# Cross-attention with quantised keys, values and probabilities: one ring of score banks, ScalarE's loop written out, value chunks stored whole

## The chip, the cores and the metric

The kernel runs on one core of one Trainium2 chip. The metric is the device time of one execution in microseconds. The kernel before was timed in three runs, and one further execution was profiled; every duration below is from that profiled execution.

## The reference

A transformer block on x (16 x 100 x 256, so 1,600 queries) and a context of 16 x 1,444 x 256 (23,104 keys), all in float32. Cut to what matters:

```python
q = (layernorm(x) @ Wq + bq) * scale      # 16 heads of 16
k, v = split(ctx @ Wkv + bkv)
q, k = fq_sym(q, axis=-1), fq_sym(k, axis=-1)      # round to 127 steps of a row
v = fq_sym(v, axis=keys)                           # 127 steps of a column
attn = softmax(q @ k.T)                            # 16 x 1600 x 23104
attn = fq_unsigned(attn, axis=-1)                  # 255 steps of the row's maximum
x = x + (attn @ v) @ Wp + bp
x = x + moe_ffn(layernorm(x))                      # 8 low-rank experts, top 2
```

The probabilities are rounded to 255 steps of the maximum of their row, so each row's maximum must be known before its exponentials are taken, while the sum of the row is over exponentials that are not rounded.

## The kernel before, in words

**Prologue (to about 484 us, then to 708 us).** Keys and values are projected and quantised, and stored in HBM: keys turned and split into parts of bf16, values as float32. Then GpSimd multiplies the values by their inverse steps in nine chunks, with rounding to f16 (`vo`, L1064), and SyncE stores each (`store_vo`) as 128 x 16 rows of 640 B, one for each partition and head. Three buffers `vin` hold the loads, two buffers `vo` the results. Behind the chunks GpSimd writes constants of the last layer (L1072 to L1084), the rows of ones of the keys `K` and `KX` (L1091, L1092) and fills of `y` and `xh` (L1098, L1099). TensorE and VectorE take the maxima of the first block meanwhile.

**Main loop (708 to about 7,828 us).** It goes over 16 heads and in each over 4 blocks of 400 queries: 64 blocks. In a block the keys come as one tile of 128 (`KX`, with 64 duplicates made void) and three bodies (regions) of 60 tiles of 128 keys, 15 groups of 4 tiles. For each tile:

- TensorE multiplies keys by queries (L1522; the KX tile L1548) into one of `S2_RING` = 3 PSUM banks of 400 floats;
- ScalarE takes the exponential into `y` (L1197; the KX tile's into `yx`, L1181), which frees the bank (`exp_done`);
- GpSimd rounds a group of four at once into `xh` (f16, L1113; `xhx` L1108);
- TensorE adds up the unrounded `y` through a column of ones in float32 (L1492, one group later, `LAG_SUM`) and the rounded `xh` times the values `vwin` (L1502, two groups later, `LAG_PV`), all into one bank `ACC`. `y` and `xh` are rings of `YR` = 5 groups.

Beside this TensorE takes the *maximum jobs* of the block to come: 78 in a block, 1 or 2 in a group (12 groups hold one, 33 hold two), each two matmuls of 489 columns (L1433), read by VectorE's tensor_reduce (L1306). Near the end of a block VectorE makes of them three bf16 parts of the row maximum (`maxima`, L1312 to L1326), TensorE turns them (L1445), ScalarE copies them (`mT`, L1157) and SyncE writes them as three further rows of the queries `QT` (`load_m`, L377). After the loop's start the results of a block are taken from `ACC` by `acc_s` (L1188), turned (L1484) and scaled (`outputs`). The last block has the same jobs, whose maxima serve nobody.

**What sets the order.** Each engine has its own program, written by hand. Semaphores count tiles, groups and jobs. TensorE's program is written out in full for all 64 blocks. ScalarE, VectorE and GpSimd run two nested loops over heads and blocks (`bodies`, branches at L413 and L415). SyncE has its own loop, in which the loads for later stand behind each other in one list: a wait for one holds all behind it. Before its loop it loads the first values (L850, once `store_vo` is done), 12 key pieces, queries, all weights of the second layer (L899 to L916), queries again, and only then enters the loop, whose first issues are `K1X` (L830) and the reload of `vwin` (L850). The bank of a tile is its number in the body modulo 3, and that of the KX tile always the last:

```python
def s2_bank(j):
    return psum[:, 4 + j % S2_RING, 0:QB]
...
pe.wait_ge(exp_done, T + S2_RING - 1)
pe.matmul(s2_bank(S2_RING - 1), KX[0:MROW, h % 2, :], queries, start=True, stop=True)
```

Since 60 is a multiple of 3, the last tile of a block and the KX tile of the next have the same bank, and so has tile 2.

Of the kernel before, what the change touches and what calls it, by code (L numbers as in the profile page):

```python
# [165 lines left out]
def build(nc, x, ctx, Wq, bq, Wkv, bkv, Wp, bp, Wr, br, W1, b1, W2, b2, A1, B1, A2, B2, out):  # L166
    stack = ExitStack()
    with stack:
# [14 lines left out]
        v_d = dram("v_int", (H * 9, P, VCH * HD), F16)  # L183
# [42 lines left out]
        with ExitStack() as st:  # L226
# [11 lines left out]
            m3 = sb("m3", [P, 3, PT + 1], BF16)  # L238
            mT = sb("mT", [3 * (PT + 1), P], BF16)
# [89 lines left out]
        main_init, ones_ready, ring_init = sem("main_init"), sem("ones_ready"), sem("ring_init")  # L329
# [56 lines left out]
        def s2_bank(j):  # L386
            return psum[:, 4 + j % S2_RING, 0:QB]
# [21 lines left out]
        S1_END = PRO_SLOTS + SLOTS_BLOCK * BLOCKS * H  # L409
# [303 lines left out]
        def _(sp):  # L713
# [135 lines left out]
            def load_values(q, body):  # L849
                sp.dma_start(vwin[:, q, :, :].rearrange("p t d -> p (t d)"),  # L850
                             v_d[ds(body, 1), :, :].rearrange("a p n -> (a p) n")).then_inc(v_in[q], 16)
# [36 lines left out]
            for q in range(VPARTS):  # L888
                load_values(q, q)
# [31 lines left out]
            def block(h, b, last, turn=-1):  # L921

                for c in range(BODY_C):
# [6 lines left out]
                    for q in range(VPARTS):  # L930
                        if q < 2:
# [3 lines left out]
                        if q == 1 and end:  # L935
                            load_qs(QX, (h + 2) % H, BLOCKS * MAIN, qx_in)
                        if q == 1 and c == BODY_C - 1:
# [8 lines left out]
                        if q == 2 and c == BODY_C - 1:  # L946
# [5 lines left out]
                        load_values(q, (h + ahead) * 9 + 3 * ((c + 1) % BODY_C) + q)  # L952
# [29 lines left out]
            for j in range(2):  # L982
                sp.wait_ge(k1x_in[j], 32 * (BODIES * H + 1))
            sp.wait_ge(qs_in, 32 * (BLOCKS * H + 2))
            sp.wait_ge(ql_in, 32 * (BLOCKS * H + 2))
            sp.wait_ge(qx_in, 32 * (H + 2))
            sp.wait_ge(q_in, 192 * (H + 1))
            sp.wait_ge(m_in, 48 * (BLOCKS * H + 1))
            sp.wait_ge(mx_in, 48 * (H + 1))
# [12 lines left out]
        def _(pool):  # L1002
# [55 lines left out]
            wait_prep_stores(pool)  # L1058
            pool.wait_ge(v_scaled, 3)
# [12 lines left out]
            pool.memset(b2n[:], 0.0).then_inc(b2n_zero, 1)  # L1072
            pool.iota(iota_i[:], pattern=[[1, E]], base=0, channel_multiplier=0).then_inc(f_const, 1)
            pool.memset(sel_e[:], 0.0).then_inc(f_zero, 1)
            pool.memset(mask_d[:], 0.0).then_inc(f_zero, 1)
            pool.wait_ge(f_zero, 2)

            pool.affine_select(out=sel_e[:], in_=sel_e[:], compare_op=ALU.not_equal, fill=1.0, base=0,
                               pattern=[[-1, E], [0, P]], channel_multiplier=1).then_inc(f_const, 1)
            seen = 2  # L1080
            for step, value in ((0, 1.0), (1, -1.0)):
                for r in range(R):
                    m = mask_d[:, step:E]
                    pool.affine_select(out=m, in_=m, compare_op=ALU.not_equal, fill=value, base=-r,  # L1084
                                       pattern=[[-R, E - step]], channel_multiplier=1).then_inc(f_zero, 1)
                    seen += 1
                    pool.wait_ge(f_zero, seen)
# [545 lines left out]
```

## Time and profile before

| | us |
|---|---|
| three runs: median (lowest to highest) | 8455.56 (8446.69 to 8458.61) |
| the profiled execution | 8446.47 |
| its span in the profile | 8444.7 |
| TensorE busy, matmuls | 7981.2 (95%), 60,567 |
| VectorE busy | 6720.7 (80%) |
| ScalarE busy | 5409.1 (64%) |
| GpSimd busy | 5195.9 (62%) |
| main loop | 708.19 to about 7,828 |

The profiled execution took 1.8 us more than its span and lies 9.1 us below the median of the three runs. The shares are of the whole span; prologue and last layer have limits of their own, so the loop has to be read apart from them.

### The profile page before, as it was taken

What the parts mean: (1) busy time and instruction counts of PE and PEld (TensorE: products, weight loads), DVE (VectorE), ACT (ScalarE), POOL (GpSimd) and SP (SyncE); (2) the same over time, 40 slices, a digit from 0 to 9 for tenths busy, and PEclk for the clock granted to TensorE, in tenths of its full rate; (3) what the DMA queues carried; (4) which work ended last, traced back from release to release, by engine and by line L of the source; (5) the groups of instructions that cost most, each with busy time, mean ns of one, the idle gap of its engine ahead of it and who ended that gap; (6) DMA issues with size and microseconds to landing.
All of it is one profiled execution on the core that took longest, in us unless ns stands there. A gap on an engine that the chain in (4) does not pass through costs nothing.

```text
span 8444.7 us, 192076 instructions
## 1 busy us (share of the span) xinstructions
PE 7981.2 (95%) x60567; PEld 2495.3 (30%) x60567; DVE 6720.7 (80%) x6600; ACT 5409.1 (64%) x12187; POOL 5195.9 (62%) x3573
## 2 busy tenths in 40 slices
PE   7956999999999999999999999999999999999688
PEld 4511222222222222222222222222222222222343
DVE  8986888888888888888888888888888878888666
ACT  2314777777777777777777777777777777777233
POOL 5756666666666666666666666666666666666356
PEclk9968999999999999999999999999999999999789
DMA  5664020202020201111110202020202020200000
GB/s 161 209 209 92 24 38 23 39 19 44 17 45 15 46 17 40 23 37 25 32 30 25 38 25 37 23 39 20 42 19 44 14 47 16 42 19 25 10 4 4
DMA packets 324035, 354.05 MB, mean 42 GB/s; under 512 B 66273, under 2 KB 306349, under 8 KB 315373
## 3 DMA queue, kind: packets, MB, share of 16 engines
q1 hardware_dynamic: 323106, 343.01, 17.4%
q8 instruction: 462, 7.57, 0.4%
q14 instruction: 425, 3.47, 0.2%
q10 hardware_dynamic: 42, 0.00, 0.0%
HBM read 264.31 MB, written 78.41 MB: 41 GB/s over the span
## 4 chain that ended last, share of the span: by engine, by line
PE 87%; issue 4%; DVE 2%; POOL 2%; ACT 2%; DMA 1%; SPq 1%; ACTq 0%; DVEq 0%; POOLq 0%
PE psum L1522 30%; PE psum L1492 26%; PE psum L1433 17%; PE psum L1502 6%; PE psum L1403 3%; ACT y L1197 2%; POOL mix L442 1%; DVE act_c L583 1%; PE psum L704 1%; DMA v_int<-vo 1%; PE psum L1484 1%; PE psum L1567 1%; PE psum L1415 1%; PE psum L677 1%; PE psum L1391 0%
## 5 line engine op out<-in xcount | busy, mean ns | idle before, releaser
L1306 DVE TENSOR_REDUCE mpart<-psum 128x1 f32<-128x978 f32 (+1 forms) x5095 | 5775.9, 1172 | 1322.1 <-PE psum L1433 1258.3
L1197 ACT ACTIVATE y<-psum 128x400 f32<-128x400 f32 x11520 | 4995.2, 506 | 1892.7 <-PE psum L1522 1814.5
L1113 POOL TENSOR_SCALAR xh<-y 128x1600 f16<-128x1600 f32 x2880 | 4398.0, 1527 | 2613.5 <-PE psum L1502 1754.8
L1522 PE MATMUL psum<-QT,K 99*128 99x400 bf16 x11520 | 2991.8, 339 | 111.4 <-ACT yx L1181 69.1
L1492 PE MATMUL psum<-y,ones 128*17 128x400 f32 x23048 | 2528.5, 506 | 0.0
L1433 PE MATMUL psum<-K,QS 48*128 48x489 bf16 x8464 | 1481.9, 380 | 88.6 <-DVE mpart L1306 34.4
L1522 PEld LDWEIGHTS psum<-QT,K 99*128 99x128 bf16 x11520 | 798.7, 97 | 2413.4 <-ACT y L1197 1700.2
L1502 PE MATMUL psum<-xh,vwin 128*16 128x400 f16 x11528 | 1017.1, 334 | 0.5 <-POOL xh L1113 0.5
L1433 PEld LDWEIGHTS psum<-K,QS 48*128 48x128 bf16 x8464 | 372.0, 93 | 1091.7 <-issue 867.3
L1492 PEld LDWEIGHTS psum<-y,ones 128*17 128x17 f32 x23048 | 401.5, 95 | 760.8 <-issue 760.5
L1502 PEld LDWEIGHTS psum<-xh,vwin 128*16 128x16 f16 x11528 | 321.6, 90 | 620.9 <-issue 364.8
L583 DVE TENSOR_TENSOR act_c<-act_a,combB 128x400 f32<-128x400 f32 x256 | 314.4, 1301 | 55.7 <-ACT act_a L476 55.7
L1403 PE MATMUL psum<-wkv,srcT 128*128 128x512 f32 x736 | 323.9, 593 | 0.0
L442 POOL TENSOR_TENSOR mix<-mix,act_c 128x400 f32<-128x400 f32 x224 | 294.4, 1350 | 2.9 <-DVE act_c L583 2.9
L476 ACT ACTIVATE act_a<-psum,b1c 128x400 f32<-128x400 f32 x256 | 152.2, 594 | 166.2 <-PE psum L693 102.0
L693 PE MATMUL psum<-t1d,b1T 128*128 128x400 f32 x512 | 216.2, 531 | 18.7 <-ACT act_a L476 17.0
L438 POOL TENSOR_SCALAR mix<-act_c 128x400 f32<-128x400 f32 x32 | 24.1, 764 | 271.5 <-DVE act_c L583 271.5
L1403 PEld LDWEIGHTS psum<-wkv,srcT 128*128 128x128 f32 x736 | 136.5, 191 | 154.2 <-issue 154.2
L1032 POOL TENSOR_TENSOR kq<-kv,kinv 128x256 f32<-128x256 f32 x200 | 118.1, 622 | 89.6 <-DVE kinv L1253 89.6
L1433 PE MATMUL psum<-K,QL 48*128 48x489 bf16 x910 | 163.4, 379 | 3.3 <-DVE mpart L1306 2.8
L1144 ACT ACTIVATE part<-rest 128x1024 bf16<-128x1024 f32 x50 | 52.9, 1058 | 168.0 <-DVE rest L1264 168.0
L1064 POOL TENSOR_TENSOR vo<-vin,vinv 128x5120 f16<-128x5120 f32 x9 | 98.6, 10963 | 84.4 <-DMA v_int<-vo 49.2
(188 smaller groups left out, 2421.7 us busy)
## 6 DMA issues: line engine op xcount, KB each, us to landing
K<-kT_parts SPq DMA_DIRECT2D x288, 240.0 KB, 8.2
vwin<-v_int SPq DMA_DIRECT2D x579, 80.0 KB, 1.9
K1X<-kT_parts SPq DMA_DIRECT2D x772, 45.8 KB
kT_parts<-part SPq DMA_DIRECT2D x135, 256.0 KB, 2.9
src<-in_ctx_dram SPq DMA_DIRECT2D x46, 512.0 KB, 4.3
v_float<-kv SPq DMA_DIRECT2D x45, 512.0 KB, 4.9
vin<-v_float SPq DMA_DIRECT2D x9, 2560.0 KB, 15.4
K<-kT_parts SPq DMA_DIRECT2D x32, 450.9 KB
```

The costliest lines, as they stand in the source:

```text
L442: pool.tensor_tensor(mix[:, f, :], mix[:, f, :], act_c[:, i % CR, :], ALU.add).then_inc(mixed, 1)
L476: act.activation(act_a[:, i % AR, :], psum[:, bank, 0:QB], ACT.Gelu_apprx_tanh, bias=b1c[:, f:f + 1])\
L583: dve.tensor_tensor(act_c[:, i % CR, :], act_a[:, i % AR, :], combB[:, e, :], ALU.mult)\
L693: pe.matmul(psum[:, bank, 0:QB], b1T[:, f * P:(f + 1) * P], t1d[:, e, :], start=False, stop=True, skip_group_check=True).then_inc(p_ready, 1)
L1113: pool.tensor_scalar(xh[:, g % YR, :, :], y[:, g % YR, :, :], INT_STEP, 0.0, ALU.mult, ALU.add)\
L1197: act.activation(y[:, s % YR, j, :], s2_bank(GT * s + j), ACT.Exp).then_inc(exp_done, 1)
L1306: dve.tensor_reduce(mpart[:, t, column], buf[:, :, 0:CHALF], AX.XY, ALU.max).then_inc(s1_free, 1)
L1403: last = pe.matmul(kv_psum(t)[:, 0:width], srcT[:, k.r, c, t * P:(t + 1) * P], w, start=(c == 0), stop=(c == DC - 1))
L1433: last = pe.matmul(buf[:, k, 0:CHALF], tile[top:end, :], keys[top:end, :], start=True, stop=True)
L1492: last = pe.matmul(ACC[32 * j:32 * j + HD + 1, :], ones[:], y[:, g % YR, j, :], start=(start and j > 0), stop=True, skip_group_check=True)
L1502: last = pe.matmul(ACC[32 * j:32 * j + HD, :], vwin[:, g % GROUPS // 5, GT * (g % 5) + j, :], xh[:, g % YR, j, :], start=False, stop=True, ...
L1522: pe.matmul(s2_bank(t), K3[0:MROW, c * REGION + t * P:c * REGION + (t + 1) * P], queries, start=True, stop=True).then_inc(s2_ready, 1)
```

## The change

1. *One ring.* The bank of a score tile is counted through the whole program, the KX tile included, and the KX tile waits for the tile three back.
2. *ScalarE written out.* Its main loop becomes 64 blocks of straight program. ScalarE's program at the turn between two blocks, before (the end of the loop's body; L1197 is the exponential of a score tile, ISA and REGISTER_ALU are waits and counts):

```order
L1196 REGISTER_ALU
L1197 ACTIVATE y<-psum 128x400
L1196 REGISTER_ALU
L1197 ACTIVATE y<-psum 128x400
L415 REGISTER_ALU
L415 COMPARE_AND_BRANCH
L413 REGISTER_ALU
L413 COMPARE_AND_BRANCH
```

and in the change, where a turn stands between the last `y` and `yx` of the next block:

```order
L1186 ACTIVATE yx<-psum 128x400
L1202 ACTIVATE y<-psum 128x400 x8
L1193 ACTIVATE acc_s<-psum 128x400
L1202 ACTIVATE y<-psum 128x400 x160
L1163 ACTIVATE mT<-psum 12x128
L1202 ACTIVATE y<-psum 128x400 x12
L1186 ACTIVATE yx<-psum 128x400
```

Branches and register work are gone; 809 instructions have become 15,185, waits included.

3. *Value chunks stored whole.* `v_int` is laid out as (9, 128, 16 x 320): a store writes 128 rows of 10,240 B, and a load of a head's chunk reads 128 rows of 640 B that lie 10,240 B apart.
4. *Constants and fills.* The rows of ones go ahead of value chunk 0, the other constants between chunks 1 and 2, and the fills of `y` and `xh` go altogether, since TensorE leaves out the groups of the first block that would have read them. GpSimd between its last chunk and the loop, before (`vo` are value chunks and stand above this piece):

```order
L1074 MEMSET sel_e 8x1024
L1075 MEMSET mask_d 128x8
L1078 AFFINE_SELECT sel_e<-sel_e 8x1024 [waits f_zero]
L1084 AFFINE_SELECT mask_d<-mask_d 128x8
L1084 AFFINE_SELECT mask_d<-mask_d 128x8 [waits f_zero] x15
L1084 AFFINE_SELECT mask_d<-mask_d 128x7 [waits f_zero] x16
L1091 MEMSET K 3x11520 [waits f_zero]
L1092 MEMSET KX 3x128
L1098 MEMSET y 128x1600 [waits vo_stored1,ones_ready,vo_stored0,vx_stored]
L1099 MEMSET xh 128x3200
L413 UNCONDITIONAL_BRANCH [waits ring_init]
```

and in the change from the maximum of the values to behind the constants, with the chunks 0 and 1 in between and chunk 2 next:

```order
L1059 ISA vabs<-vmax 128x256 [waits v_max]
L1085 MEMSET K 3x11520 [waits v_stored1,k_stored2,k_stored1,v_stored2,v_stored0,v_absmax,k_stored0,k_turned]
L1087 MEMSET KX 3x128 [waits ones_ready]
L1097 ISA
L1097 TENSOR_TENSOR vo<-vin,vinv 128x20x16x16 [waits vin_in0,v_scaled,ones_ready]
L1097 TENSOR_TENSOR vo<-vin,vinv 128x20x16x16 [waits vin_in1]
L1065 MEMSET b2n 128x512
L1066 IOTA iota_i 100x8
L1067 MEMSET sel_e 8x1024
L1068 MEMSET mask_d 128x8
L1071 AFFINE_SELECT sel_e<-sel_e 8x1024 [waits f_zero]
L1077 AFFINE_SELECT mask_d<-mask_d 128x8
```

After its last chunk, `vox` and its fill GpSimd now enters its loop.

5. *Last block.* No jobs, no maxima, no turning, and no loads for them. VectorE's loop goes over 63 blocks, and what it does for the last one stands behind it.
6. *Maxima.* A tensor_scalar and two tensor_copy become tensor_tensor (`logs` is a tile filled with one number).

The diff, cut to its core:

```diff
-        v_d = dram("v_int", (H * 9, P, VCH * HD), F16)
+        v_d = dram("v_int", (9, P, H * VCH * HD), F16)
...
-        S1_END = PRO_SLOTS + SLOTS_BLOCK * BLOCKS * H
+        LASTB = BLOCKS * H - 1
+        S1_END = PRO_SLOTS + SLOTS_BLOCK * LASTB + 2
...
-                sp.dma_start(v_d.rearrange("(h c) p n -> c p h n", c=9)[c, :, :, :],
-                             vo[:, c % 2, :, :, :].rearrange("p h t d -> p h (t d)")).then_inc(vo_stored[c % 2], 16)
+                sp.dma_start(v_d[c, :, :], vo[:, c % 2, :, :, :].rearrange("p h t d -> p (h t d)")).then_inc(vo_stored[c % 2], 16)
...
-                             v_d[ds(body, 1), :, :].rearrange("a p n -> (a p) n")).then_inc(v_in[q], 16)
+                             v_d[chunk, :, ds(head * VCH * HD, VCH * HD)]).then_inc(v_in[q], 16)
...
+                finish = last and turn == BLOCKS - 1
...
-                        if q < 2:
+                        if q < 2 and not finish:
...
-                        if q == 1 and c == BODY_C - 1:
+                        if q == 1 and c == BODY_C - 1 and not finish:
...
             for c in range(9):
+                if c == 2:
+                    constants()
...
-            pool.memset(y[:, YR - LAG_SUM:YR, :, :], 1.0).then_inc(ring_init, 1)
-            pool.memset(xh[:, YR - LAG_PV:YR, :, :], 0.0).then_inc(ring_init, 1)
-            pool.wait_ge(ring_init, 2)
...
-                    act.activation(yx[:], s2_bank(S2_RING - 1), ACT.Exp).then_inc(exp_done, 1)
+                    act.activation(yx[:], s2_bank(tiles_before(h, b, 0) - 1), ACT.Exp).then_inc(exp_done, 1)
...
-                        if c == BODY_C - 1 and s == TURN_AT and j == 0:
+                        if c == BODY_C - 1 and s == TURN_AT and j == 0 and block_of(h, b) < LASTB:
...
-                        act.activation(y[:, s % YR, j, :], s2_bank(GT * s + j), ACT.Exp).then_inc(exp_done, 1)
-            bodies(act, body)
+                        act.activation(y[:, s % YR, j, :], s2_bank(tiles_before(h, b, c) + GT * s + j), ACT.Exp).then_inc(exp_done, 1)
+            for h in range(H):
+                for b in range(BLOCKS):
+                    for c in range(BODY_C):
+                        body(h, b, c)
...
-                dve.tensor_scalar(mx[:, 1, :], mx[:, 2, :], float(np.log(PMAX)), None, ALU.add).then_inc(m_step, 1)
+                dve.tensor_tensor(mx[:, 1, :], mx[:, 2, :], logs[:], ALU.add).then_inc(m_step, 1)
...
-                dve.tensor_copy(m3[:, 0, :], mx[:, 1, :]).then_inc(m_step, 1)
+                dve.tensor_tensor(m3[:, 0, :], mx[:, 1, :], mx[:, 1, :], ALU.max).then_inc(m_step, 1)
...
-            bodies(dve, body)
-            outputs(BLOCKS * H, S1_END, 0)
+            with dve.Fori(0, LASTB) as B:
+                for c in range(BODY_C):
+                    body(B, c)
+            outputs(LASTB, S1_END - 2, 0)
+            outputs(BLOCKS * H, S1_END - 2, 2)
...
-            pe.sem_inc(summed, YR - LAG_SUM)
+            pe.sem_inc(summed, YR)
...
-            pe.wait_ge(ring_init, 2)
...
-                        pe.matmul(s2_bank(t), K3[0:MROW, c * REGION + t * P:c * REGION + (t + 1) * P], queries,
+                        pe.matmul(s2_bank(T + t), K3[0:MROW, c * REGION + t * P:c * REGION + (t + 1) * P], queries,
...
-                    for _ in range(count):
+                    for _ in range(0 if B == LASTB else count):
...
-                        pe.wait_ge(exp_done, T + S2_RING - 1)
-                        pe.matmul(s2_bank(S2_RING - 1), KX[0:MROW, h % 2, :], queries, start=True, stop=True)\
+                        pe.wait_ge(exp_done, T)
+                        pe.matmul(s2_bank(T - 1), KX[0:MROW, h % 2, :], queries, start=True, stop=True)\
...
-                    if c or g != 0:
+                    if (c or g != 0) and not (B == 0 and c == 0 and g < 0):
                         sum_group(g, False)
```

## Rows read from the trace of the kernel before

**Rows 1.** Windows, inside the loop: busy us (instructions) by engine, PEclk, DMA share, GB/s

```profile
2200.00:6600.00 4400.00, 4318.94 (x35211) 1237.71 (x35211) 3570.85 (x3447) 3129.98 (x7249) 2742.43 (x1823) 1.00 0.15 31
```

**Rows 2.** Timeline at a turn between blocks (start, us, ..., [idle before <-releaser])

```profile
927.32 0.59 PE L1433 MATMUL psum<-K,QL 48*128 48x489 bf16 x4
...
927.84 0.51 PE L1522 MATMUL psum<-QT,K 99*128 99x400 bf16 x2
...
931.75 0.34 PE L1548 MATMUL psum<-QT,KX 99*128 99x400 bf16 x1
...
932.36 0.59 PE L1433 MATMUL psum<-K,QS 48*128 48x489 bf16 x4
...
933.29 0.50 ACT L1181 ACTIVATE yx<-psum 128x400 f32<-128x400 f32 x1 [1.96 <-PE psum L1522]
...
933.85 0.74 PE L1522 MATMUL psum<-QT,K 99*128 99x400 bf16 x2 [0.90 <-ACT yx L1181]
```

**Rows 3.** List of waits, whole program (waiting <- for whom: us, times, longest)

```profile
ACT yx L1181 <- issue: 77.1, 34, 2.6
...
PE psum L1522 <- ACT yx L1181: 69.1, 64, 1.6
...
POOL vo L1064 <- DMA v_int<-vo: 49.2, 5, 28.2
```

**Rows 4.** Timeline of GpSimd ahead of the loop

```profile
512.36 10.96 POOL L1064 TENSOR_TENSOR vo<-vin,vinv 128x5120 f16<-128x5120 f32 x1 [16.11 <-DMA vin<-v_float]
...
581.56 10.96 POOL L1064 TENSOR_TENSOR vo<-vin,vinv 128x5120 f16<-128x5120 f32 x1 [28.25 <-DMA v_int<-vo]
...
680.17 0.52 POOL L1072 MEMSET b2n<- 128x512 f32 x1
...
693.82 9.69 POOL L1091 MEMSET K<- 3x11520 f32 x1 [0.16 <-POOL mask_d L1084]
```

**Rows 5.** Timeline of TensorE, first tile and first value group of the second body

```profile
708.19 0.49 PE L1548 MATMUL psum<-QT,KX 99*128 99x400 bf16 x1 [52.89 <-POOL xh L1099]
...
755.80 0.35 PE L1502 MATMUL psum<-xh,vwin 128*16 128x400 f16 x4
```

**Rows 6.** Windows, 8 us behind one of the four turns with a fall

```profile
1598.00:1606.00 8.00, 6.55 (x39) 1.56 (x35) 4.44 (x5) 4.00 (x10) 3.50 (x3) 0.79 0.04 11
```

**Rows 7.** Timeline of SyncE: the loads of values

```profile
687.34 1.30 SPq L850 DMA_DIRECT2D vwin<-v_int  x3
...
748.91 0.38 SPq L850 DMA_DIRECT2D vwin<-v_int  x1
```

**Rows 8.** One source line, L850: landing of its loads

```profile
DMA to landing us min/median/max: 1.8/2.0/3.0
```

**Rows 9.** Windows, at the start of the loop

```profile
710.00:720.00 10.00, 9.67 (x59) 2.36 (x58) 5.62 (x6) 6.64 (x16) 5.11 (x4) 0.80 1.05 208
```

**Rows 10.** Timeline of ScalarE, groups with jobs

```profile
808.95 1.69 ACT L1197 ACTIVATE y<-psum 128x400 f32<-128x400 f32 x4 [0.80 <-PE psum L1522]
811.13 1.69 ACT L1197 ACTIVATE y<-psum 128x400 f32<-128x400 f32 x4 [0.49 <-PE psum L1522]
...
816.19 1.87 ACT L1197 ACTIVATE y<-psum 128x400 f32<-128x400 f32 x4 [0.81 <-PE psum L1522]
818.57 1.69 ACT L1197 ACTIVATE y<-psum 128x400 f32<-128x400 f32 x4 [0.51 <-PE psum L1522]
```

**Rows 11.** Timeline of VectorE: an operation of the maxima before the loop, one in it

```profile
625.17 10.97 DVE L1317 TENSOR_SCALAR mx<-mx 128x4 f32<-128x4 f32 x1
...
809.71 0.23 DVE L1314 TENSOR_TENSOR mx<-mx,qstep 128x4 f32<-128x4 f32 x1 [0.22 <-DVE mx L1312]
```

**Rows 12.** The page: TensorE's busy time, queues of instructions (packets, MB, share)

```profile
PE 7981.2 (95%) x60567; PEld 2495.3 (30%) x60567; DVE 6720.7 (80%) x6600; ACT 5409.1 (64%) x12187; POOL 5195.9 (62%) x3573
...
q8 instruction: 462, 7.57, 0.4%
q14 instruction: 425, 3.47, 0.2%
```

More of the change, by code:

```diff
@@ L934, in block @@
                             load_k1x(head, 2 * nxt + q, q)
-                        if q == 1 and end:
+                        if q == 1 and end and not finish:
                             load_qs(QX, (h + 2) % H, BLOCKS * MAIN, qx_in)
-                        if q == 1 and c == BODY_C - 1:
+                        if q == 1 and c == BODY_C - 1 and not finish:
                             after_job(at + OWN - 1)
@@ L945, in block @@
                                 load_m_tail(sp, (h + 1) % 3)
-                        if q == 2 and c == BODY_C - 1:
+                        if q == 2 and c == BODY_C - 1 and not finish:
                             after_job(at + N_JOBS[c] + 1)
@@ L1058, in _, with constants @@
             wait_prep_stores(pool)
+            def constants():
+                pool.memset(b2n[:], 0.0).then_inc(b2n_zero, 1)
+                pool.iota(iota_i[:], pattern=[[1, E]], base=0, channel_multiplier=0).then_inc(f_const, 1)
+                pool.memset(sel_e[:], 0.0).then_inc(f_zero, 1)
+                pool.memset(mask_d[:], 0.0).then_inc(f_zero, 1)
+                pool.wait_ge(f_zero, 2)
+                pool.affine_select(out=sel_e[:], in_=sel_e[:], compare_op=ALU.not_equal, fill=1.0, base=0,
+                                   pattern=[[-1, E], [0, P]], channel_multiplier=1).then_inc(f_const, 1)
+                seen = 2
+                for step, value in ((0, 1.0), (1, -1.0)):
+                    for r in range(R):
+                        m = mask_d[:, step:E]
+                        pool.affine_select(out=m, in_=m, compare_op=ALU.not_equal, fill=value, base=-r,
+                                           pattern=[[-R, E - step]], channel_multiplier=1).then_inc(f_zero, 1)
+                        seen += 1
+                        pool.wait_ge(f_zero, seen)
+                pool.sem_inc(f_const, 1)
+            pool.wait_ge(v_absmax, 1)
+            two_ones = float(np.array([0x3F803F80], np.uint32).view(np.float32)[0])
+            pool.memset(K3[NROW:MROW, :].bitcast(F32), two_ones).then_inc(ones_ready, 1)
+            pool.wait_ge(ones_ready, 1)
+            pool.memset(KX[NROW:MROW, :, :].rearrange("p a n -> p (a n)").bitcast(F32), two_ones).then_inc(ones_ready, 1)
+            pool.wait_ge(ones_ready, 2)
             pool.wait_ge(v_scaled, 3)
             for c in range(9):
+                if c == 2:
+                    constants()
                 pool.wait_ge(vin_in[c % 3], 16 * (c // 3 + 1))
@@ L1071, in _ @@
             pool.memset(vox[0:DUP, :, :], 0.0).then_inc(vx_zero, 1)
[L1072 to L1087, printed above, removed]
-            pool.sem_inc(f_const, 1)
-            two_ones = float(np.array([0x3F803F80], np.uint32).view(np.float32)[0])
-            pool.memset(K3[NROW:MROW, :].bitcast(F32), two_ones).then_inc(ones_ready, 1)
-            pool.memset(KX[NROW:MROW, :, :].rearrange("p a n -> p (a n)").bitcast(F32), two_ones).then_inc(ones_ready, 1)
             pool.wait_ge(vx_stored, 16)
@@ L1351, in body @@
                     if c == BODY_C - 1 and s == MAX_AT:
[L1352 to L1353 removed]
+                        maxima(B + 1, B + 1, at + n)
                     if c == BODY_C - 1 and s == TURN_AT:
@@ L1578, in body @@
                         value_group(body_of(h, b, c), 0)
-                    if c or g != 0:
+                    if (c or g != 0) and not (B == 0 and c == 0 and g < 0):
                         value_group(body_of(h, b, c), g)
```

44 lines of the change are left out of this document (21 added, 23 removed).

## The prediction, as put on record before the changed kernel ran

> **What bounds the kernel now.** I read the main loop first, since 64 blocks of about 111 us are most of the time. In a stretch of 4,400 us well inside it TensorE is busy for 98.2%, at full granted clock, VectorE for 81%, ScalarE for 71% and GpSimd for 62% [rows 1]. So a change of the loop is worth only what it takes off TensorE's idle time, some 81 us in that stretch of forty blocks, and what ScalarE or VectorE save by themselves is worth nothing. Next I looked where this idle time sits, in the timeline around a turn from one block to the next [rows 2]. There is the order: KX tile, tiles 0 and 1, two pairs of jobs, and then tile 2, which goes to the bank that the KX tile has just filled. Inside a block a tile that follows such jobs starts 0.52 us after them (927.32 to 927.84). At the turn it starts 1.49 us after them (932.36 to 933.85), marked as released by ScalarE's exponential of the KX tile, and this pair of tiles lasts 0.74 us instead of 0.51, because its second tile waits for the next exponential. ScalarE began that exponential at 933.29, although the KX tile had started at 931.75 and ScalarE had been idle for 1.96 us. The list of waits gives the sum: TensorE waited 69.1 us for yx in 64 blocks, 1.08 on average, and 34 times the exponential of yx followed idle time in which ScalarE waited for nothing that the profile shows, 77.1 us in all or 2.27 each [rows 3]. Nothing but the two loop branches and register work stands there in ScalarE's program (the order rows above).
>
> Last I read the stretch ahead of the loop. GpSimd works off nine value chunks, is held 28.25 us ahead of one by a store [rows 4] and 49.2 us ahead of five in all [rows 3], then writes constants from 680.17 and the rows of ones, and TensorE starts the loop at 708.19, having waited 52.89 us for GpSimd's last fill [rows 5].
>
> **The change, part by part.**
>
> *Turns of the blocks.* With the continuous ring, the KX tile takes the bank after the last tile's, so it needs the exponential of the tile three back, and no longer that of the last tile. Tile 2 still needs that of the KX tile. With ScalarE written out, no branch stands ahead of yx: the exponential can follow its tile by the usual half microsecond, from about 932.25 instead of 933.29. Both of TensorE's losses go: 1.08 of waiting and 0.74 - 0.51 = 0.23 of stretching, 1.31 per turn. There are 63 turns: 63 x 1.31 = 83 us. From below: nothing else may be hidden there, so the least is the 0.9 us of the row shown without the stretch, 57 us; from above the whole 1.49 - 0.52 + 0.23 = 1.2 plus 0.3 of slack that lets ScalarE fall back less afterwards, 95 us. I take 83, the value of the waits' average. What is late next is the ordinary exchange between score banks and exponentials, which every group has already. At four of the turns the granted clock falls to the lower level (1.2 GHz) for some 3 us; windows of 8 us there show 0.79, all four alike (one is shown) [rows 6]. Each costs 8 x 0.21 = 1.7 us. Each of them follows the idle time of a turn; without it I take the falls to be gone, 4 x 1.7, of which I count 6 us, as one may come elsewhere. Bounds 0 and 7.
>
> *Start of the loop.* The constants and the rows of ones leave the path; the constants (13.6 us from 680.17 to 693.82) now stand behind chunk 1, where GpSimd waits 28.25 us for a store anyway [rows 4], so this wait covers them; the rows of ones (9.69 + 0.20) stand ahead of chunk 0, where it waited 16 us for data [rows 4]. Were those covers gone, they would cost 13.6 and 9.9 again. TensorE then has to wait for its first values: SyncE issues three loads from 687.34 [rows 7], the third lands at about 690.4. So the loop could start 708.19 - 690.4 = 17.8 us earlier. But SyncE has a long list behind these loads (key regions, queries, weights of the second layer) and issues the first reload of values only at 748.91 [rows 7]; it lands up to 3.0 us later [rows 8]. TensorE needs these values at its value group at 755.80 [rows 5], 47.6 us after its start. The change leaves that list as it was. With the earlier start, and with the groups without content of the first block gone (some 1.5 us), it will need them at 690.4 + 47.6 - 1.5 = 736.5 and get them at 751.7: a stall of 15.2 us. And after a stall the clock starts low again: the first 10 us of the loop show a granted clock of 0.80 [rows 9], with the part before it 2.9 us of work lost. So 17.8 + 1.5 - 15.2 - 2.9 = 1.2 us stay.
>
> *Whole stores of value chunks.* A store of 2,048 rows of 640 B becomes 128 rows of 10,240 B, the same bytes. It shortens the chain of chunks, and with it everything on SyncE's list, so its gain comes whole. The 49.2 us [rows 3] of GpSimd's waiting bound it above, and less than nothing bounds it below, as loads of chunks read between the stores. Since the input loads of 2,560 KB stay, most of that wait turns into a wait for them; 13.6 us of it are now filled by constants. I take 8 us (3 to 11). The loads still fetch 128 rows of 640 B, only farther apart; no cost. Together the start gives 9 us, with 1 and 26 as ends.
>
> *Last block.* All 78 jobs go, with the maxima and their transposition. In a block of 45 groups, 78 - 45 = 33 groups hold two jobs. ScalarE's exponentials of a group with one job start 2.18 us apart (808.95 to 811.13), with two 2.38 us (816.19 to 818.57) [rows 10]. The 2.18 is the pace at which tiles and exponentials release each other, so a group with none keeps it: 33 x 0.20 = 6.6, and with the turn in the middle of the chunk (811.13 to 816.19, two groups in 5.06 instead of 4.36) 7.3 to 8 us. Bounds 5 and 15 (if groups without jobs come down by a quarter more). I take 8.
>
> *Maxima.* Two of these small operations are blocked before the loop, for 10.97 us the first, exactly while GpSimd works on a chunk [rows 11]; VectorE's result has 50 us of slack there, so whatever becomes of it costs 0. In the loop they take 0.2 us each, once in a block, on an engine that is 81% busy: 0. On that point the Trainium skill speaks against the edit: by "SBUF — State Buffer", section "Who interferes with whom", tensor_tensor has no two-port mode, but with both inputs in SBUF it still contends with GpSimd's reads. The trace agrees with it: the two-input product at 809.71 lasted 0.23 us, to the end of GpSimd's rounding [rows 11]. By the page the edit would win nothing; were it free, the maxima would come 11 us earlier for the operation shown, and the sum would be the same by both.
>
> **The sum:** 83 + 6 + 9 + 8 = 106 us from the profiled execution's 8446.5: 8340.5. The median of three runs is 9 us above the profiled one, the fastest of them 0.2 above; I add a quarter of it: 8343 us.
>
> **Rivals.** (A) *The reload isn't late*, because SyncE's list shortens with the chain or has less to wait for than I read. Then the start gives 26 instead of 9: 8326 us. For it: many of its issues take 0.4 us and only a few 3 to 9. Against: the list is unchanged and the next load of keys stands behind it too.
> (B) *ScalarE's program must be fetched and comes late.* The written-out program has 15,185 instructions instead of 809. TensorE's instruction queue moved 7.57 MB in 462 packets for its 2 x 60,567 instructions, 62.5 B each [rows 12], so ScalarE's would be 0.95 MB, or 116 packets of the size of the other queue's (3.47 MB in 425) [rows 12]. If each came as late as the loop branch does now, ScalarE late by 2.27 us and TensorE by 1.31, the change would lose 116 x 1.31 = 152 us more: 8495 us, slower than before. It decides from 106 / 116 = 0.9 us of TensorE's time per packet. Against it: TensorE itself runs straight on through 462 packets and is 98% busy. The Trainium skill sides with that: "Runtime: NRT & Kernel Launch", section "Instruction fetch mechanics", has straight-line programs fetched ahead and taken branches out of the window paying for a fetch; no run here yet shows it for ScalarE.
> (C) *Half of the turn's loss stays.* GpSimd and VectorE still branch at each turn, and another wait may take the place: 42 us less, 8385 us. Against it: both are idle for 0.9 us and more around it.
>
> **How the numbers follow.** Chances: forecast 0.72, A 0.13, C 0.08, B 0.07. A measurement of this kernel can tell about 0.2%, 17 us, from no change. The forecast's own bounds: turns 57 to 95, clock 0 to 7, last block 5 to 15, start 1 to 26; not all at one end, so 8318 to 8374. The range reaches to A, but not to C and B, which hold 0.15: 8312 to 8378. Faster by over 0.2% are the forecast, A and C, 0.93; of B 0.03 lies within 0.2% (fewer packets late) and 0.04 is slower.
>
> **What would show it.** Right: TensorE's wait for yx nearly gone; turns without a fall of the clock; the loop starting near 682 with a single stall of about 15 us at the first value group of the second body; the last block some 8 us shorter than the others. Wrong: TensorE waiting for ScalarE with "issue" as ScalarE's reason at regular distances (B); waits for GpSimd at turns (C); no stall in the first block (A).

## The result, and the profile after

| us | before | changed | ratio, 95% interval |
|---|---|---|---|
| median of 17 runs each | 8451.74 | 8433.74 | 0.9979 [0.9973, 0.9986] |
| span of the profiled execution | 8444.7 | 8429.8 | |

The change takes 0.2% off, 18 us of the 106 that were forecast; the measured time lies 56 us above the range. The window of [rows 1] in the changed kernel:

```profile
2200.00:6600.00 4400.00, 4366.20 (x35161) 1255.51 (x35163) 3571.45 (x3444) 3117.57 (x7243) 2738.82 (x1821) 1.00 0.15 30
```

TensorE is busy for 99.2% now, 98.2% before, but it issued 35,161 matmuls in this stretch and not 35,211: busier, and no farther. So the gain in idle time was spent inside the busy time. The KX tile opens each block, and its starts divide the execution. Changed kernel, TensorE's timeline, KX tiles of blocks 1, 2 and 64:

```profile
681.90 0.49 PE L1558 MATMUL psum<-QT,KX 99*128 99x400 bf16 x1 [45.03 <-DMA vwin<-v_int]
...
809.90 0.34 PE L1558 MATMUL psum<-QT,KX 99*128 99x400 bf16 x1
...
7706.11 0.34 PE L1558 MATMUL psum<-QT,KX 99*128 99x400 bf16 x1
```

and before, blocks 2 and 64 (block 1 starts at 708.19 [rows 5]):

```profile
820.69 0.34 PE L1548 MATMUL psum<-QT,KX 99*128 99x400 bf16 x1
...
7711.82 0.34 PE L1548 MATMUL psum<-QT,KX 99*128 99x400 bf16 x1
```

| us | before | changed | difference | forecast |
|---|---|---|---|---|
| to the KX tile of block 2 | 820.69 | 809.90 | -10.8 | -9 |
| from there to the KX tile of block 64 (62 blocks) | 6891.1 | 6896.2 | +5.1 | -89 (63 turns) |
| the rest of the span | 732.8 | 723.7 | -9.1 | -8 |

Start and end came as forecast. All that is missing is in the 62 blocks between: 111.15 us each before, 111.23 now. Yet the turn itself did what was foretold. Timeline of the changed kernel around one:

```profile
921.05 0.34 PE L1558 MATMUL psum<-QT,KX 99*128 99x400 bf16 x1
...
921.43 0.50 ACT L1186 ACTIVATE yx<-psum 128x400 f32<-128x400 f32 x1 [0.80 <-PE psum L1558]
...
921.66 0.59 PE L1444 MATMUL psum<-K,QS 48*128 48x489 bf16 x4
...
922.18 0.54 PE L1532 MATMUL psum<-QT,K 99*128 99x400 bf16 x2
```

The exponential of the KX tile follows 0.38 us behind the start of its tile (1.54 us in [rows 2]), tile 2 starts 0.52 us behind the jobs instead of 1.49, and its pair lasts 0.54 us instead of 0.74. Behind the first block, which holds a stall told of below, no block stands out by 1.8 us any more, as four did before. In the list of waits TensorE's row for yx has shrunk to 0.3 us (69.1 us in [rows 3]), GpSimd waits 28.7 us for stores instead of 49.2, and TensorE's ordinary wait for `y` has grown from 37.8 to 48.9 us:

```profile
ACT yx L1186 <- PE psum L1558: 54.8, 64, 4.2
...
PE psum L1532 <- ACT y L1202: 48.9, 119, 0.6
...
POOL vo L1097 <- DMA v_int<-vo: 28.7, 5, 13.7
...
PE psum L1532 <- ACT yx L1186: 0.3, 1, 0.3
```

The loss is in an ordinary group. Timeline of the changed kernel, one group with two single jobs between its pairs of tiles:

```profile
906.23 0.51 PE L1532 MATMUL psum<-QT,K 99*128 99x400 bf16 x2
...
906.67 0.38 PE L1444 MATMUL psum<-K,QS 48*128 48x489 bf16 x2
906.69 1.69 ACT L1202 ACTIVATE y<-psum 128x400 f32<-128x400 f32 x4 [0.59 <-PE psum L1532]
...
906.99 0.60 PE L1532 MATMUL psum<-QT,K 99*128 99x400 bf16 x2
```

ScalarE begins 0.46 us behind the group's first tile (906.23 to 906.69), and the second pair lasts 0.60 us, since the group's fourth tile waits for the exponential of the first. A group of the same kind before:

```profile
907.59 0.51 PE L1522 MATMUL psum<-QT,K 99*128 99x400 bf16 x2
...
907.97 1.69 ACT L1197 ACTIVATE y<-psum 128x400 f32<-128x400 f32 x4 [0.51 <-PE psum L1522]
...
908.35 0.52 PE L1522 MATMUL psum<-QT,K 99*128 99x400 bf16 x2
```

There it was 0.38 us (907.59 to 907.97), and the second pair lasted 0.52 us. The profile counts that wait of 0.08 us as TensorE's busy time, as it lies inside a row of two matmuls.

**Where the 0.08 us come from** is seen in the built programs. In front of a group's first exponential ScalarE waits for three semaphores: `summed` and `rounded_y` (the ring slot is free, long before) and `s2_ready` (the tile is there, last of all). One of them stands on the exponential itself, the others in a wait instruction ahead of it. With registers in the loop `s2_ready` stood on the exponential. With constants, in the program written out, the builder put `s2_ready` and `rounded_y` into the wait instruction and left `summed` on the exponential:

```
before   EventSemaphore [rounded_y]   RegisterAlu [summed]   Activation [s2_ready]
changed  EventSemaphore [s2_ready, rounded_y]                Activation [summed]
```

So in the changed kernel the exponential is taken up only after the arrival of the tile has released another instruction. This is my theory P (the place of the wait). Its rivals: F, ScalarE is held up by fetching or by the length of its straight program; R, the ring that runs on is the worse sequence; N, wait instructions cost by their number.

### The profile page after: what moved, and what is told of

Its sections match the earlier page's. It is cut to its first block and busy times, and to the rows that moved or that the text cites. A ratio compares the mean times of both kernels' runs of the same rounds, so it can differ in the third digit from the quotient of the medians.

```text
span 8429.8 us, 176589 instructions
## 1 busy us (share of the span) xinstructions
PE 8040.4 (95%) x60394; PEld 2517.5 (30%) x60394; DVE 6627.4 (79%) x6516; ACT 5391.9 (64%) x12186; POOL 5189.8 (62%) x3571
## 3 DMA queue, kind: packets, MB, share of 16 engines
q14 instruction: 223, 1.82, 0.1%
## 5 line engine op out<-in xcount | busy, mean ns | idle before, releaser
L1316 DVE TENSOR_REDUCE mpart<-psum 128x1 f32<-128x978 f32 (+1 forms) x5017 | 5686.0, 1172 | 1300.4 <-PE psum L1444 1202.0
L1532 PE MATMUL psum<-QT,K 99*128 99x400 bf16 x11520 | 3107.3, 339 | 50.5 <-ACT y L1202 48.9
L1532 PEld LDWEIGHTS psum<-QT,K 99*128 99x128 bf16 x11520 | 834.5, 97 | 2491.5 <-ACT y L1202 1972.2
L1444 PE MATMUL psum<-K,QS 48*128 48x489 bf16 x8334 | 1440.4, 379 | 88.0 <-DVE mpart L1316 34.4
L1512 PE MATMUL psum<-xh,vwin 128*16 128x400 f16 x11520 | 1015.5, 334 | 12.0 <-DMA vwin<-v_int 11.3
```

What stands on the lines that cost most here:

```text
L1316: dve.tensor_reduce(mpart[:, t, column], buf[:, :, 0:CHALF], AX.XY, ALU.max).then_inc(s1_free, 1)
L1444: last = pe.matmul(buf[:, k, 0:CHALF], tile[top:end, :], keys[top:end, :], start=True, stop=True)
L1512: last = pe.matmul(ACC[32 * j:32 * j + HD, :], vwin[:, g % GROUPS // 5, GT * (g % 5) + j, :], xh[:, g % YR, j, :], start=False, stop=True, ...
L1532: pe.matmul(s2_bank(T + t), K3[0:MROW, c * REGION + t * P:c * REGION + (t + 1) * P], queries, start=True, stop=True).then_inc(s2_ready, 1)
```

## The experiments

Each changes the kernel named with it in the one respect given; "turn to turn" is worked out from the KX tiles of blocks 2 and 64. Experiments 1 to 4 have one set of runs of the kernel before beside them (median 8444.42 us), 5 to 8 a second (8453.58) and 9 and 10 a third (8455.63), on another chip than the first. So a few us between times of different sets say little; the starts of the tiles in the traces are compared there.

**1. The last wait on the exponential.** The same three waits, `s2_ready` written first:

```diff
-                    act.wait_ge(summed, ...)
-                    act.wait_ge(rounded_y, ...)
                     for j in range(GT):
                         act.wait_ge(s2_ready, ...)
+                        if j == 0:
+                            act.wait_ge(summed, ...)
+                            act.wait_ge(rounded_y, ...)
```

> The changed kernel with one edit: for the first exponential of each group ScalarE's wait for its score tile (s2_ready) is written ahead of those for summed and rounded_y. In the built program s2_ready then stands on the exponential itself, and the two others in a wait instruction ahead of it; in the changed kernel it is the other way round. Same waits, same number of instructions (15,185). Theory P (place of the wait): in the changed kernel the first exponential of a group starts 0.461 us after its tile instead of 0.379, and in part of the groups TensorE waits for it. With the edit: 0.379 again, turn to turn 109.7 us (before 111.07 less the 1.31 of a turn) instead of 111.2, whole kernel 8433.7 - 62 x 1.5 = about 8341 us. Theory F (the straight program's fetch or length holds ScalarE up): unchanged, 8434. Theory R (the ring that runs on puts tiles and exponentials into a worse sequence): unchanged, 8434.

Measured: 8323.52 us, 0.9855 [0.9839, 0.9872] of before (8444.42 in these runs). Timeline of a group of the same kind:

```profile
905.22 0.51 PE L1533 MATMUL psum<-QT,K 99*128 99x400 bf16 x2
...
905.61 1.69 ACT L1203 ACTIVATE y<-psum 128x400 f32<-128x400 f32 x4 [0.51 <-PE psum L1533]
...
905.98 0.52 PE L1533 MATMUL psum<-QT,K 99*128 99x400 bf16 x2
```

The exponential begins 0.39 us behind its tile, the second pair lasts 0.52. KX tiles of blocks 2 and 64:

```profile
810.16 0.34 PE L1559 MATMUL psum<-QT,KX 99*128 99x400 bf16 x1
...
7600.98 0.34 PE L1559 MATMUL psum<-QT,KX 99*128 99x400 bf16 x1
```

Turn to turn 109.53 us. P's number was 109.7 and 8341; F and R said no change and are out as causes of the loss. Against the changed kernel each block is 1.70 us shorter, 105 us in 62 blocks. The same edit also shortens the last block, from 108.7 to 104.8 us (KX tile to the first matmul of the last layer). That block has no jobs: 3.8 us over its 45 groups, 0.085 for each. The start gains nothing: the KX tile of block 2 comes at 810.16 instead of 809.90, because TensorE now asks for its values earlier and waits 13.2 us for them instead of 11.3.

**2 and 3. Two wait instructions, behind the tile's arrival or ahead of it.** Both kernels have 18,065 ScalarE instructions and the same five waits ahead of a group's first exponential, with two that were reached long ago; only the order in which they are written differs:

```
two_behind  EventSemaphore [main_init, s2_ready]   EventSemaphore [table_ready, rounded_y]  Activation [summed]
two_ahead   EventSemaphore [main_init, rounded_y]  EventSemaphore [table_ready, summed]     Activation [s2_ready]
```

> The changed kernel, where the first exponential of each group waits for two more semaphores that were reached long ago (main_init, table_ready), so written that the built program has a wait instruction with s2_ready and main_init, then a second with rounded_y and table_ready, then the exponential with summed: two steps behind the arrival of the tile instead of one. Theory P: tile to first exponential longer by another step, about 0.46 + 0.04 to 0.08 us, and the loop slower by up to 45 x that in a block, most likely +1.5 to 3.7 us a block, 8530 to 8670 us. Theory F: 2,880 more instructions in 15,185, a fifth more of whatever the fetch costs, that is 93 x 0.2 = 19 us, tile to exponential the same for most groups. Theory R: no change, 8434.

Measured: 8503.13 us (two runs), 1.0067 [1.0046, 1.0087]. Timeline of a group, and the queue of instructions on the page:

```profile
906.19 0.51 PE L1537 MATMUL psum<-QT,K 99*128 99x400 bf16 x2
...
906.70 1.69 ACT L1207 ACTIVATE y<-psum 128x400 f32<-128x400 f32 x4 [0.64 <-PE psum L1507]
...
906.95 0.65 PE L1537 MATMUL psum<-QT,K 99*128 99x400 bf16 x2
```

```profile
q14 instruction: 244, 2.00, 0.1%
```

> The same five waits and the same number of instructions as in the run before (e2_two_behind), but s2_ready stands on the exponential and both wait instructions ahead of it. Theory P: as with one wait instruction ahead, tile to exponential 0.379, about 8341 us. A theory N (each further wait instruction costs ScalarE time wherever it stands): as slow as e2_two_behind, and slower than the changed kernel. Theories F and R: 8434 to 8453.

Measured: 8327.68 us (two runs), 0.9859 [0.9839, 0.9879]. KX tiles of blocks 2 and 64:

```profile
810.03 0.34 PE L1563 MATMUL psum<-QT,KX 99*128 99x400 bf16 x1
...
7606.03 0.34 PE L1563 MATMUL psum<-QT,KX 99*128 99x400 bf16 x1
```

With one more instruction behind the arrival the exponential begins 0.51 us after its tile, the second pair lasts 0.65 us and turn to turn is 112.3 us (112.15 for the shortest block). With both ahead of it turn to turn is 109.61 us, 0.08 more than with one, and all of that lies in the one group of a block where the `mT` copies stand. The number of instructions is nearly free, their place costs 175 us. N falls, and so does F. P expected 8530 to 8670 for experiment 2, and it came below that. The size of the step was right (0.045 us, where 0.04 to 0.08 were expected); it was taken 45 times in a block, but by the starts of the tiles it reaches TensorE in 24 groups only, 1.1 us a block and not 1.5 to 3.7.

**4. ScalarE's loops and the ring of before, the rest as changed.**

```diff
-            for h in range(H):
-                for b in range(BLOCKS): ...
+            with act.Fori(0, H - 1) as h:
+                with act.Fori(0, BLOCKS) as b: ...
```

> The changed kernel with the ring of before (bank by the tile's number in its body, KX tile in the last bank) and with ScalarE's nested loops again (the last block alone stands behind them, as its maxima are left out). All else of the change stays: value chunks stored whole, constants and fills, last block, maxima. Theory P: tile to first exponential 0.379, a turn costs 1.31 us again: turn to turn 111.0 to 111.1, four falls of the clock again; whole kernel 8451.7 less what the start (10.8) and the last block (9.2) gave: about 8432 us, the same as the changed kernel, by other means. If the start and the last block gave something else than their traces say, it shows here: a gain of these parts under 10 us would give 8440 or more.

Measured: 8427.43 us, 0.9977 [0.9968, 0.9987]: the same time as the changed kernel, by other means. The waits that had gone are there again (in 62 turns):

```profile
PE psum L1537 <- ACT yx L1186: 64.6, 62, 1.4
...
ACT yx L1186 <- issue: 56.9, 25, 2.5
```

Turn to turn 111.15 us as before, and five of the blocks last 112.6 to 115.6 us, as four did before (112.9 to 113.0). What the written-out program gained at the turns it had lost in the groups, to within 5 us.

**5. The ring of before in experiment 1's kernel.**

```diff
-                        pe.wait_ge(exp_done, T)
-                        pe.matmul(s2_bank(T - 1), KX[0:MROW, h % 2, :], ...)
+                        pe.wait_ge(exp_done, T + S2_RING - 1)
+                        pe.matmul(s2_bank(S2_RING - 1), KX[0:MROW, h % 2, :], ...)
```

> e1_ready_first (8323.5 us, turn to turn 109.53) with the ring of before: the bank is the tile's number in its body modulo 3, the KX tile always has the last one and waits for the exponential of the block's last tile. What the ring that runs on is worth by itself, with ScalarE written out and its waits well placed. Theory B (the turn's loss was ScalarE's branch alone): in the trace of before the last exponential ended at 931.33, before the KX tile could start (931.75), so the KX tile's wait hardly matters: turn to turn 109.5 to 109.8, whole kernel 8324 to 8340. Theory G (the ring carried half of it or more): turn to turn 110.2 or more, 8365 us or more.

Measured: 8321.73 us, 0.9845 [0.9830, 0.9860].

```profile
809.62 0.34 PE L1559 MATMUL psum<-QT,KX 99*128 99x400 bf16 x1
...
7600.43 0.34 PE L1559 MATMUL psum<-QT,KX 99*128 99x400 bf16 x1
```

Turn to turn 109.53 us, the same. With ScalarE written out the ring that runs on is worth nothing, so what held the turn up was ScalarE's loop end. (The ring alone, with the loops kept, was not run.)

**6. The weights' loads late.**

```diff
-            for third in range(3):
-                load_ffn(third)
...
+            load_ffn(0)
             with sp.Fori(0, 2) as b:
                 block(H - 1, b, True)
             for b in range(2, BLOCKS):
+                load_ffn(b - 1)
                 block(H - 1, b, True, b)
```

> e1_ready_first with the loads of the last layer's weights taken out of SyncE's list ahead of its loop, and put between the blocks of the last head, in three parts. The stall at the first value group of the second body (11.25 us in the changed kernel, waiting for vwin, whose reload SyncE issues after these loads) and the low clock behind it should go. Theory S (the reload is late because of this list): first turn to turn from 128.55 to about 113 to 115, whole kernel 8323.5 - 13 = about 8310 us, if the parts fit in between the reloads of the last head. Theory T (the reload is late for another reason, say the store or the rate of the key regions' transfers): the stall stays, 8323 us or more.

Measured: 8308.56 us, 0.9827 [0.9814, 0.9841], the fastest of all. KX tiles of blocks 1 and 2, and SyncE's reload of values (at 739.36 in the changed kernel):

```profile
681.33 0.49 PE L1558 MATMUL psum<-QT,KX 99*128 99x400 bf16 x1 [45.04 <-DMA vwin<-v_int]
...
793.59 0.34 PE L1558 MATMUL psum<-QT,KX 99*128 99x400 bf16 x1
```

```profile
719.01 0.37 SPq L852 DMA_DIRECT2D vwin<-v_int  x1
```

The first block takes 112.3 us instead of 128.6, block 2 starts 16.6 us earlier than in experiment 1's kernel, and TensorE waits for no values in the first block. Theory S holds. In the time of the whole kernel it is 13.2 us against experiment 5, of the same set.

**7. The old form of the store.** `v_int` and its store as before, in experiment 1's kernel.

> e1_ready_first with the value chunks stored as before (2,048 rows of 640 B instead of 128 rows of 10,240 B). By the forecast's step for the store the chain of chunks gets about 8 us longer and everything on SyncE's list with it: first tile of the loop at 689 to 690 instead of 681.6, the stall as long as before, whole kernel 8331 us. If the store's form is worth nothing, 681.6 and 8323.5.

Measured: 8334.45 us, 0.9857 [0.9841, 0.9872]. First tile, and GpSimd's wait for stores:

```profile
689.02 0.49 PE L1560 MATMUL psum<-QT,KX 99*128 99x400 bf16 x1 [34.41 <-DMA vwin<-v_int]
```

```profile
POOL vo L1098 <- DMA v_int<-vo: 34.7, 5, 14.7
```

7.4 us later, as forecast, and the KX tile of block 2 comes 10.0 us later (820.19). GpSimd's own waits tell of 6.2 of the 7.4 (34.7 against 28.5 us in experiment 1's kernel). The stall is as long as there (13.4 and 13.2 us). The rest of the 10.0 goes with the clock: in the 15 us behind the stall it is granted 0.65, and 0.78 there, which is 2.0 us of work.

**8. Rows of ones and constants behind the chunks again.** In experiment 1's kernel, the fills still left out.

> e1_ready_first with the rows of ones and the constants behind the last value chunk again (the fills of y and xh stay out): 23.3 us of GpSimd's work between the last chunk and the loop. By the forecast's step for the start the loop begins at about 672.8 + 23.3 = 696 instead of 681.6, 14.8 us later, but SyncE's list is not touched, so the stall of 11.3 us and the low clock behind it go: only some 1 to 4 us slower, 8325 to 8328 us. Rival: TensorE's stall isn't set by SyncE's list but comes at a fixed distance from the loop's start; then 14 us slower, 8338.

Measured: 8325.15 us, 0.9845 [0.9830, 0.9860].

```profile
697.43 0.49 PE L1558 MATMUL psum<-QT,KX 99*128 99x400 bf16 x1 [60.48 <-POOL KX L1101]
...
810.41 0.34 PE L1558 MATMUL psum<-QT,KX 99*128 99x400 bf16 x1
```

The loop starts 15.8 us later and block 2 only 0.2 us later (810.16 in experiment 1). What it saved was a stall of 13.2 us, not the 11.3 of the changed kernel that I had written. With the weights' loads where they are, moving GpSimd's work gained nothing.

**9. One part alone on the kernel before:** ScalarE written out, `s2_ready` written first.

> The kernel before with one part of the change alone: ScalarE's loop over the 64 blocks written out, with s2_ready's wait written first for the first exponential of a group. The old ring, the old stores, constants, last block and maxima stay. Theory P with B (all of the loop's gain is the branch, if the waits stand well): turn to turn 109.5 instead of 111.15, 63 x 1.62 = 102 us less, about 8350 us, and the start as before (first tile at 708.2, no stall). If the ring or another part were needed for it, less than that.

Measured: 8343.26 us, 0.9869 [0.9851, 0.9886].

```profile
820.38 0.34 PE L1552 MATMUL psum<-QT,KX 99*128 99x400 bf16 x1
...
7612.24 0.34 PE L1552 MATMUL psum<-QT,KX 99*128 99x400 bf16 x1
```

Turn to turn 109.55 us. One part of six, with the order of waits that the change did not have, takes 112 us off the kernel before. Experiment 1, with all parts, took off 121 and experiment 5, with all but the ring, 132, each of its own runs of before; those differ by 9 us between the two, so the other parts are worth some 9 to 20 us together (experiment 5 ran on the chip of this one and is the nearer comparison).

**10. The old operations of the maxima,** in experiment 6's kernel.

```diff
-                dve.tensor_tensor(mx[:, 1, :], mx[:, 2, :], logs[:], ALU.add)
+                dve.tensor_scalar(mx[:, 1, :], mx[:, 2, :], float(np.log(PMAX)), None, ALU.add)
-                dve.tensor_tensor(m3[:, 0, :], mx[:, 1, :], mx[:, 1, :], ALU.max)
+                dve.tensor_copy(m3[:, 0, :], mx[:, 1, :])
```

> e6_weights_late with the maxima's tensor_scalar and two tensor_copy in place again (logs stays, unread). My forecast's step: worth nothing, since the operations before the loop have 50 us of slack and those in it take 0.2 us each: 8308.6 us, within 2. Rival: in the loop a blocked operation of VectorE holds back the jobs behind it, and TensorE waits: turn to turn more than 109.52 and uneven, 8312 or more.

Measured: 8309.91 us, 0.9827 [0.9809, 0.9844], the same. VectorE's timeline in it:

```profile
625.59 3.72 DVE L1324 TENSOR_TENSOR mx<-mx,qstep 128x4 f32<-128x4 f32 x1
629.35 0.17 DVE L1327 TENSOR_SCALAR mx<-mx 128x4 f32<-128x4 f32 x1
```

The operation that took 10.97 us in [rows 11] takes 0.17 here: it now falls between two chunks of GpSimd, and the product ahead of it is the one that is blocked.

## Why the prediction was wrong

**Turns (83 us): the step is right, but it was made for the turn alone.** "The exponential can follow its tile by the usual half microsecond" held for yx (0.38 us), and experiments 5 and 9 show that ScalarE's loop end was all of the loss at a turn. With the waits well placed a block is 111.147 - 109.529 = 1.62 us shorter, where I had 1.31 and 0.1 for the clock: 100 us in 62 blocks against 89. By the starts of the tiles 1.41 us of it lie in a block's first group, the falls of the clock partly among them, and 0.15 in the group with the `mT` copies, which the forecast did not have. What failed is the premise that writing the program out changes nothing inside the group. It was never costed: I counted the branches that went, and not what the waits of the 45 groups of a block became. Of the 45 groups of a block (read from the starts of its tiles in the changed kernel and in experiment 1), 26 have fewer than four job matmuls between their pairs of tiles. Of these 24 last 0.08 to 0.10 us longer, one 0.05 and one (behind `acc_s`) no longer, 2.1 us in all; the 19 that have four there lose nothing, and some of them give 0.03 to 0.09 us back. Net of that 1.70 us: 105 us in 62 blocks, which took back the 100. The program of the change, with each instruction's waits, showed it before any run; I read it without them on ScalarE.

**Rival B named the right engine and the wrong cause.** ScalarE did hold TensorE up, but through the place of a wait and not through fetching. The instruction queue moved less than before:

```profile
q8 instruction: 460, 7.54, 0.4%
q14 instruction: 223, 1.82, 0.1%
```

425 packets before [rows 12], 223 now, though the program has grown from 809 to 15,185 instructions: the loops had fetched more than the straight program does. Experiment 2 puts 2,880 instructions on top and the queue grows by 0.18 MB, 62.5 B each, the size I had taken from TensorE's. The trace of before shows what the loop's end was: at each of the 63 turns 2.39 to 3.06 us pass between ScalarE's compare-and-branch and its next instruction (L415), and in each of these gaps, 0.91 to 1.33 us behind the branch, exactly one packet of 8,192 B begins on q14. So the Trainium skill's statement ("Runtime: NRT & Kernel Launch", section "Instruction fetch mechanics": straight programs are fetched ahead, a taken branch out of the fetched window waits for a fetch) agrees with what is seen here: such a gap at every loop end, and no wait of ScalarE marked "issue" in the 64 blocks of experiment 3, 18,065 straight instructions. (Experiment 2's list has 65 waits of `y` marked "issue": one in each block, always at its 29th tile, 1.33 us as a rule, and the stall. Experiment 3 stands idle for 1.20 us at the same tile and marks it with TensorE, so this is no fetch.)

**The clock (6 us): right.** Behind the first, no block of the changed kernel is more than 0.3 us longer than the shortest.

**Start (9 us): right in its parts.** First tile at 681.90, forecast 690.4 - 8 = 682.4. The stall that I expected at the second body's first value group is there, and SyncE's reload comes where the list puts it:

```profile
741.88 0.51 PE L1512 MATMUL psum<-xh,vwin 128*16 128x400 f16 x4 [11.25 <-DMA vwin<-v_int]
```

```profile
678.82 1.29 SPq L852 DMA_DIRECT2D vwin<-v_int  x3
...
739.36 0.38 SPq L852 DMA_DIRECT2D vwin<-v_int  x1
```

It lasts 11.3 us, forecast 15.2: SyncE's list had moved forward by 9.6 us (748.91 to 739.36) and not by 8, and TensorE asked for the values at 730.6, 48.7 us after its start, where I had 46.1. (The 751.7 of the forecast should have been 748.91 + 3.0 = 751.9; it changes nothing.) What the forecast left out is that the earlier loop also begins at a lower clock: its first 10 us are granted 0.50, those of the loop before 0.71 (708.2 to 718.2), 2.1 us of work. Around the stall it was low again, 0.65:

```profile
681.00:691.00 10.00, 9.10 (x35) 2.01 (x39) 5.79 (x5) 6.08 (x14) 4.26 (x4) 0.50 1.08 151
740.00:750.00 10.00, 8.12 (x48) 1.77 (x48) 4.52 (x4) 3.66 (x9) 2.32 (x2) 0.65 0.19 50
```

Experiments 6 to 8 confirm each term: 7.4 us for the store at the first tile (forecast 8), nothing for moving GpSimd's work, and 16.6 us at block 2 for the list (forecast 15.2 + 2.9). The stall could be seen in the profile before, and so could its remedy.

**Last block (8 us): right in size.** To the end of the span it is 9.1 us in the changed kernel, of which 6.4 lie in the block itself (115.1 to 108.7 us, to the first matmul of the last layer) and 2.7 in the last layer, whose length varies from 612.3 to 617.9 us over these profiles and which the forecast did not speak of. With the waits in order the block takes 104.8 us. By its last tile it is 6.5 us shorter than the others in the changed kernel (103.1 against 109.6 us behind its KX tile). Experiment 9 keeps the jobs and has 108.0 us there, experiment 1 has 99.3: the jobs were worth 8.7 us once the waits stood well.

**Maxima (0): right.** The two-input product was the one blocked here. VectorE's rows, and GpSimd's:

```profile
624.31 3.94 DVE L1324 TENSOR_TENSOR mx<-mx,qstep 128x4 f32<-128x4 f32 x1
628.29 0.16 DVE L1327 TENSOR_TENSOR mx<-mx,logs 128x4 f32<-128x4 f32 x1
```

```profile
617.27 10.97 POOL L1097 TENSOR_TENSOR vo<-vin,vinv 128x5120 f16<-128x5120 f32 x1 [1.84 <-DMA v_int<-vo]
```

The product ends at 628.25, and GpSimd's chunk at 617.27 + 10.97 = 628.24. That is the behaviour that the Trainium skill gives ("SBUF — State Buffer", section "Who interferes with whom"), now for a wait of 3.94 us; the edit that was to avoid it exchanged one blocked operation for another, and neither is on the path.

The sum without the missed step would have been right: experiment 1, the change with only its waits put in order, is at 0.9855 of before, some 121 us less, where 106 were forecast. That is inside the range, though the parts were not exact: the turns gave more than their term (100 us for 89).

## What to carry to other kernels

When a loop is written out, look at every instruction that waits for more than one semaphore: the one that is reached last must stand on the working instruction and the others ahead of it. On the path of tile, exponential, tile, a wait instruction that was released last cost 0.08 us here wherever no other work covered it, together as much as all the loop ends. And TensorE got busier here while it issued no more matmuls in the same stretch, because it waited inside its rows: compare counts, and the length of a pair, not the busy share. Last, a start that is pulled forward is worth only what the next load in the queue allows: clear the queue first.

## What the runs showed of the hardware that was not expected

- The start of a group's first ACTIVATE behind its tile's matmul: 0.380 us with its semaphore on the instruction, 0.461 with it in one wait instruction ahead, 0.506 with two. Two further wait instructions that are passed earlier cost nothing there (0.380).
- Those 0.08 us reach TensorE in 24 of 45 groups, and not where four job matmuls (0.59 us) lie between the pairs of tiles. That these cover them was read from starts; no run was made for it, but the last block, which has no jobs, bears it out: there the 45 groups differ by 3.8 us, 0.085 each.
- A straight program of 15,185 instructions on ScalarE made the second instruction queue smaller, from 3.47 to 1.82 MB. At each loop end before, one packet of 8,192 B stood in a gap of 2.39 to 3.06 us behind the branch.
- The same loop started 26 us earlier began at a lower granted clock: 0.50 over its first 10 us, 0.71 before.
- After each turn's idle time had gone, the falls of the granted clock in the loop were gone too. Whether they hang on that idle time itself, or on the sequence around it, was not tried apart; experiment 4, with the idle time back, has five blocks of 112.6 to 115.6 us again.
